# Lookup and pair products of a recommendation model: low tables moved to VectorE, lookups spread among transpositions, and the output written as a row

## The chip, the cores and the metric

The kernel runs on one core of a Trainium2 chip. The metric is device time in microseconds. The figure for a kernel is the median of several runs; durations inside a run come from one profiled execution.

## The reference

For 2048 samples, 26 categorical ids each pick a row of 128 numbers from one of 26 tables (one of 125,000 rows, nine of 12,500, four of 1,250, twelve of 1,000). With the sample's dense row of 128 these make 27 vectors. The kernel computes all dot products between them and feeds a small network:

```python
e = jnp.stack([tbl_0[ids[:, 0]], ..., tbl_25[ids[:, 25]]], axis=1)
sd = jnp.einsum('bfd,bd->bf', e, dense)
ss = jnp.einsum('bfd,bgd->bfg', e, e)
z = jnp.concatenate([dense, sd, ss[:, iu, ju]], axis=1)
h = jnp.concatenate([z, dense], axis=1)
h = jnp.maximum(h @ W_top1 + b_top1, 0.0)
h = jnp.maximum(h @ W_top2 + b_top2, 0.0)
y = h @ W_top3
```

W_top1 is 607 x 512, W_top2 512 x 256, W_top3 256 x 1. All is float32.

## The kernel before

The 2048 samples are 16 tiles of 128, worked on in 8 steps of two tiles (even tile a, odd tile b). Three sources fill `vec`, which holds the 27 vectors of each sample with the feature number in the partitions; it has three slots, one a tile.

- **Gathered rows.** GpSimd issues one indirect DMA for each tile and feature (L337), in batches of four (`BATCH[k]`, k = 0 to 3), 16 a tile. The first two tiles have an extra batch k = 4 (`NB`), in the buffer of `h2` (named h in the trace). TensorE transposes a batch into a PSUM bank (L400), ScalarE copies the bank to `vec` (L579). Batch k of tile n goes to the row buffer of tile n - 2, so GpSimd waits for that tile's transposition.
- **Lookups.** Ten tables of 1000 rows are kept in SBUF, split in `tab_hi` (rounded to fp32r) and `tab_lo` (the rest). For lookup x of step i TensorE spreads the ids of a pair of tables over all partitions (L362, `ps_id`), VectorE makes two one-hot blocks by comparison (L776), and TensorE multiplies them with both parts of the table: 16 matmuls of 256 columns (L387, L388). Two lookups share a bank, a "pair", which ScalarE copies to `vec` (L589, or L594 where the slots are not neighbours). There are two one-hot buffers and one `ps_id`, so the lookups go hand in hand with VectorE. In step 0 only six tables are looked up (the extra batches stand in for four).
- **The dense tile.** TensorE transposes it (L408), ScalarE copies it to `dense_t` (L600) and to `vec` (two copies, L602).

When a tile's vectors are there, TensorE forms the Gram matrix of each sample, in four quarters of 32 matmuls of 26 columns (L423; plain fp32, which the trace records as two instructions each, x64 a quarter). ScalarE and VectorE copy it to `gram` (L260), and SP moves eight blocks of it by DMA to `z`, in `zh_lo`. ScalarE and VectorE split `z` in high and low parts (`split_z`, L634, L643, L805, L808), and layers one, two and three follow one and two steps later (L442, L472, L482), in fp32r, three matmuls for each product of the first two. Layer three takes `h2` as the stationary side and one column of weights, so the result is one column for each tile (four matmuls a step, plain fp32, eight records). ScalarE gathers the columns in `y` (L629); at the very end TensorE transposes `y` (L564), ScalarE copies it to `y_t` (L756) and SP writes it out.

The transposed batches, pairs and dense tiles share three PSUM banks. `copy_order` writes down by hand the order in which TensorE begins them (BEGUN) and ScalarE ends its copies (DONE); `place_items` picks the bank that is free first, and `begin_item` (L365) waits for the copy that frees it. The order of TensorE's instructions is written out in `first_half` and `second_half`, that of ScalarE and VectorE in the lists at the ends of their blocks.

At the start SP loads the ten tables into six staging buffers (which lie in `gram` and in `vec`), ScalarE rounds each (`split_high`, L570), and the low part is subtracted, by VectorE for tables 0 to 5 (L784) and by GpSimd for tables 6 to 9, between the gathers of tile 0 and those of tile 1:

```python
if n == 0:
    for x in range(NX0, NX):
        pool.wait_ge(s_hi, x + 1)
        nc.gpsimd.tensor_sub(tab_lo[...], staged[...], tab_hi[...])
```

The pair (1, 0) and the first Gram copy wait for all of them, since they overwrite staging buffers. The weights come in seven loads through the two halves of `wraw` (L665) and are split by ScalarE (L649, L654) and VectorE (L818, L823), after one sum of two parts of W_top1 (`add_w1`, L814).

At the end (the last tile's Gram products, L744 to L756) ScalarE issues two of the block moves itself (L748), then does layer two's relu of step 6, `y` of step 6, and the splits, relu and copies of step 7.

## Time and profile before

| | |
|---|---|
| median of 3 runs | 406.11 us (406.05 to 406.36) |
| the profiled execution | 404.68 us, of it 402.7 us span |
| mean granted TensorE clock | 0.959 of full speed |
| TensorE matmuls | 340.2 us busy, 84% of the span |
| VectorE | 250.8 us, 62% |
| ScalarE | 193.6 us, 48% |
| GpSimd | 266.3 us, 66% |
| DMA | 29.65 MB |

In rows of the trace PE is TensorE's matmuls, PEld its weight loads, DVE VectorE, ACT ScalarE, POOL GpSimd, SP SyncE; ACTq is the issuing of DMAs in ScalarE's queue. Times are us from the start of the span; a row's second number is the duration of the group, and behind an arrow stands what ended the idle time before it. Matmuls are pipelined, so two that follow each other at 0.12 us each show 0.28 us. x64 counts the instructions of a merged row. L numbers are lines of the kernel.

### The profile page before, as it was taken

The numbers are of one execution on the slowest core, as the hardware profiler recorded it, in microseconds if no ns is written. First come the engines' busy times: TensorE is split into PE (matmuls) and PEld (weight loads), VectorE is DVE, ScalarE is ACT, GpSimd is POOL, SyncE is SP. The second block draws the span as 40 slices with busy tenths as digits, with TensorE's granted clock in tenths as the row PEclk, the third lists the DMA queues.
The fourth block names the chain that finished last, engine by engine and source line by source line (L and its number), as shares of the span: only waits on it lengthen the run. The fifth ranks groups of instructions, "written<-read, shape, count | busy, mean of one in ns | idle before, by whom it ended". The sixth has DMA issues, their size and how long they took to land.

```text
span 402.7 us, 13904 instructions
## 1 busy us (share of the span) xinstructions
PE 340.2 (84%) x6271; PEld 316.3 (79%) x6271; DVE 250.8 (62%) x265; ACT 193.6 (48%) x302; POOL 266.3 (66%) x278
## 2 busy tenths in 40 slices
PE   0967284987999999989999989988999999977566
PEld 0856274977999899988988888988989898867565
DVE  3895373677866785678658776677657875633211
ACT  4466145273445464464636444555527364556222
POOL 5789777777777777777777777777777777300000
PEclk9999587898999999999999999999999999999968
DMA  8992135222122322232132212231222222110110
GB/s 210 239 220 66 42 112 152 55 70 65 54 75 64 76 55 63 73 80 55 54 82 67 69 54 72 64 82 55 61 78 71 63 55 80 43 21 4 23 20 1
DMA packets 21719, 29.65 MB, mean 74 GB/s; under 512 B 6753, under 2 KB 15487, under 8 KB 21661
## 3 DMA queue, kind: packets, MB, share of 16 engines
q0 software_dynamic: 8544, 17.36, 16.0%
q1 hardware_dynamic: 11737, 9.53, 10.0%
q10 hardware_dynamic: 1379, 1.88, 1.5%
q8 instruction: 49, 0.80, 0.8%
q14 instruction: 10, 0.07, 0.1%
HBM read 25.60 MB, written 0.01 MB: 64 GB/s over the span
## 4 chain that ended last, share of the span: by engine, by line
PE 68%; POOL 16%; issue 7%; ACT 4%; DVE 3%; DMA 1%; ACTq 1%
PE ps_t L387 15%; PE ps_t L388 14%; POOL rows L337 12%; PE ps_g L423 11%; PE ps_g L442 10%; PE ps_g L472 6%; PE ps_t L400 6%; POOL tab_lo L344 2%; PE ps_g L482 2%; POOL h L337 2%; DVE onehot L776 2%; PE ps_id L362 2%; PE ps_t L455 1%; ACT vec L589 1%; ACT vec L594 1%
## 5 line engine op out<-in xcount | busy, mean ns | idle before, releaser
L337 POOL DMA_INDIRECT rows<-in_tbl,ids_all x256 | 246.8, 964 | 79.6 <-issue 75.7
L776 DVE TENSOR_TENSOR onehot<-ps_id,entry_f 125x1024 fp32r<-125x1024 f32 x152 | 179.3, 1219 | 61.4 <-PE ps_t L388 39.2
L387 PE MATMUL ps_t<-onehot,tab_hi 125*128 125x256 f32 x608 | 162.0, 300 | 15.5 <-DVE onehot L776 11.1
L388 PE MATMUL ps_t<-onehot,tab_lo 125*128 125x256 f32 x608 | 155.8, 289 | 0.0
L387 PEld LDWEIGHTS ps_t<-onehot,tab_hi 125*128 125x128 f32 x608 | 120.1, 198 | 20.7 <-issue 10.2
L388 PEld LDWEIGHTS ps_t<-onehot,tab_lo 125*128 125x128 f32 x608 | 120.5, 198 | 1.6
L579 ACT COPY vec<-ps_t 128x512 f32<-128x512 f32 (+1 forms) x84 | 81.1, 1018 | 46.3 <-PE ps_t L400 44.6
L423 PE MATMUL ps_g<-vec 128*26 128x26 f32 x4096 | 53.0, 192 | 8.5 <-issue 4.4
L423 PEld LDWEIGHTS ps_g<-vec 128*26 128x26 f32 x4096 | 43.9, 104 | 19.5 <-issue 10.5
L400 PE MATMUL ps_t<-ident,rows 128*128 128x128 f32 x256 | 41.5, 285 | 16.4 <-DMA rows<-in_tbl,ids_all 15.4
L260 ACT COPY gram<-ps_g 26x832 f32<-26x832 f32 x32 | 27.0, 843 | 58.1 <-PE ps_g L423 57.9
L589 ACT COPY vec<-ps_t 128x512 f32<-128x512 f32 x23 | 27.5, 1198 | 40.2 <-PE ps_t L388 40.1
L400 PEld LDWEIGHTS ps_t<-ident,rows 128*128 128x128 f32 x256 | 28.7, 142 | 19.2 <-DMA rows<-in_tbl,ids_all 16.6
L260 DVE COPY gram<-ps_g 26x832 f32<-26x832 f32 x32 | 32.8, 1024 | 9.6 <-PE ps_g L423 9.1
L442 PE MATMUL ps_g<-zh_hi,w_hi 128*128 128x256 f32 x112 | 32.7, 292 | 2.6 <-ACT gram L260 1.6
L442 PE MATMUL ps_g<-zh_hi,w_lo 128*128 128x256 f32 x112 | 31.7, 283 | 0.0
L442 PE MATMUL ps_g<-zh_lo,w_hi 128*128 128x256 f32 x112 | 31.7, 283 | 0.0
L594 ACT COPY vec<-ps_t 128x256 f32<-128x256 f32 x30 | 17.9, 715 | 22.7 <-PE ps_t L388 21.4
L799 DVE SCALAR_TENSOR_TENSOR zh_lo<-ps_g,zh_hi 128x256 fp32r<-128x256 f32 x28 | 11.2, 420 | 26.3 <-ACT zh_hi L617 26.3
L351 POOL DMA_DIRECT2D zh_lo<-gram x3 | 1.8, 608 | 34.3 <-DVE gram L260 34.3
L442 PEld LDWEIGHTS ps_g<-zh_hi,w_hi 128*128 128x128 f32 x112 | 21.4, 191 | 3.6 <-ACT gram L260 3.2
L442 PEld LDWEIGHTS ps_g<-zh_lo,w_hi 128*128 128x128 f32 x112 | 21.4, 191 | 0.0
(69 smaller groups left out, 294.5 us busy)
## 6 DMA issues: line engine op xcount, KB each, us to landing
rows<-in_tbl,ids_all POOLq DMA_INDIRECT x256
gram<-in_tbl SPq DMA_DIRECT2D x6, 448.0 KB
vec<-in_tbl SPq DMA_DIRECT2D x4, 448.0 KB
wraw<-in_W_top ACTq DMA_DIRECT2D x7, 256.0 KB
zh_lo<-gram SPq DMA_DIRECT2D x32, 36.0 KB
rows_d<-in_r_dense_features SPq DMA_DIRECT2D x32, 32.0 KB
zh_lo<-gram SPq DMA_DIRECT2D x16, 31.5 KB
zh_lo<-gram SPq DMA_DIRECT2D x15, 28.0 KB
```

The source lines that it names most:

```text
L260: last = copy(gram[64 * t:64 * t + F, :, q * JJ:(q + 1) * JJ].rearrange("v c (b g) -> v c b g", b=2), ps_g[t][32 * q:32 * q + F, :, 0:GROU ...
L337: pool.indirect_dma_start(out=row_buffer(n, k)[:, slot, :], out_offset=None, in_=tables[f], in_offset=bass.IndirectOffsetOnAxis(ap=ids_all ...
L387: nc.tensor.matmul(o, tab_hi[0:PK, x, b, :], onehot[0:PK, part, k, :], start=(b == 0), stop=False)
L388: last = nc.tensor.matmul(o, tab_lo[0:PK, x, b, :], onehot[0:PK, part, k, :], start=False, stop=(b == NK - 1))
L400: last = nc.tensor.transpose(ps_t[BANK[item]][:, slot, :], row_buffer(n, k)[:, slot, :], ident[:])
L423: last = nc.tensor.matmul(ps_g[n % TS][32 * q:32 * q + F, g // GROUPS, (g % GROUPS) * F:(g % GROUPS + 1) * F], at[:, s, 1:V], at[:, s, 0:F ...
L442: last = nc.tensor.matmul(h1_out(i, n), w[:, c, cols], x[:, c, :], start=(c == 0 and w is w1_hi and x is zh_hi), stop=(c == 1 and w is w1_lo))
L472: last = nc.tensor.matmul(h2_out(n), w[:, c, cols], x[:, H1AT[c], :], start=(c == 0 and w is w2_hi and x is zh_hi), stop=(c == H1C - 1 and ...
L579: last = nc.scalar.copy(vec[:, n % NSLOT, :, 1 + f:2 + f + step * (count - 1):step] .rearrange("p s f -> p f s"), bank[:, at:at + count, :])
L589: last = nc.scalar.copy(vec[:, a:a + 2].rearrange("p t s v -> p (t s) v")[:, :, 1 + f:2 + f + step:step] .rearrange("p s f -> p f s"), ban ...
L594: last = nc.scalar.copy(vec[:, slot, :, 1 + f:2 + f + step:step].rearrange("p s f -> p f s"), bank[:].rearrange("p (f t) s -> p f t s", f= ...
L776: last = nc.vector.tensor_tensor(onehot[0:PK, part], ps_id[0:PK, x % 2:x % 2 + 1, :].broadcast_to((PK, HK, SB)), entry_f[0:PK, part * HK:( ...
```

## The change

Five things are changed:

1. The four low tables that GpSimd made are made by VectorE, between the one-hots of step 1. GpSimd's queue then has only gathers up to the end. ScalarE's `split_high` of tables 3 to 7 comes earlier.
2. In step 0's second half TensorE does the Gram products of tile 0 in two lumps and lookups 0 to 6 of step 1 between the transpositions of tile 1 (before: lookups 0 to 3); step 1's first half then has lookups 7, 8 and 9, with the last ahead of tile 2's last two batches. The splits of the weights move back accordingly, those of W_top2 into step 1's second half.
3. In every step the dense tile is transposed and copied right behind the even tile's first batch, not its third; SP loads it ahead of the block moves.
4. Layer three has the weights as the stationary side and `h2` as the moving one, so its result is one row of 256 samples. ScalarE copies it to a row `y` (in `wraw`) and issues its DMA in each step. The transposition and the copy `y_t` at the end are gone.
5. The end: all Gram products of tile 15 come ahead of the second half of layer two of step 6; the dense chunk of layer one of step 7 comes ahead of layer three of step 6; the halves of step 7's layer two go to different banks, and each has its own relu wait.

The orders of banks in `copy_order` follow. The diff, without the lines that only rename semaphores and repeat orders:

```diff
+        elif i == 1:
+            begun += [("pair", i, 4), ("rows", a, 0), ("dense", i, 0), ("rows", a, 1), ("rows", a, 2), ("rows", a, 3)]
+            done += [("rows", a, 0), ("dense", i, 0), ("rows", a, 1), ("pair", i, 4), ("rows", a, 2), ("rows", a, 3)]
         else:
-            begun += [("pair", i, 2), ("rows", a, 0), ("pair", i, 3), ("rows", a, 1), ("rows", a, 2), ("dense", i, 0),
+            begun += [("pair", i, 2), ("rows", a, 0), ("dense", i, 0), ("pair", i, 3), ("rows", a, 1), ("rows", a, 2),
                       ("pair", i, 4), ("rows", a, 3)]
-            done += [("pair", i, 2), ("rows", a, 0), ("rows", a, 1), ("pair", i, 3), ("rows", a, 2), ("dense", i, 0),
+            done += [("pair", i, 2), ("rows", a, 0), ("dense", i, 0), ("rows", a, 1), ("pair", i, 3), ("rows", a, 2),
                      ("rows", a, 3), ("pair", i, 4)]
-        begun += [("pair", i + 1, 0)] * more + [("rows", b, 0), ("rows", b, 1)] + [("pair", i + 1, 1)] * more
-        begun += [("rows", b, 2), ("rows", b, 3)] + [("rows", b, NB)] * (i == 0)
-        done += [("rows", b, 0)] + [("pair", i + 1, 0)] * more + [("rows", b, 1)] + [("pair", i + 1, 1)] * more
-        done += [("rows", b, 2), ("rows", b, 3)] + [("rows", b, NB)] * (i == 0)
+        if i == 0:
+            begun += [("pair", 1, 0), ("pair", 1, 1), ("rows", b, 0), ("rows", b, 1), ("pair", 1, 2), ("rows", b, 2),
+                      ("rows", b, 3), ("pair", 1, 3), ("rows", b, NB)]
+            done += [("pair", 1, 0), ("rows", b, 0), ("pair", 1, 1), ("rows", b, 1), ("rows", b, 2), ("pair", 1, 2),
+                     ("rows", b, 3), ("rows", b, NB), ("pair", 1, 3)]
+        else:
+            begun += [("pair", i + 1, 0)] * more + [("rows", b, 0), ("rows", b, 1)] + [("pair", i + 1, 1)] * more
+            begun += [("rows", b, 2), ("rows", b, 3)]
+            done += [("rows", b, 0)] + [("pair", i + 1, 0)] * more + [("rows", b, 1)] + [("pair", i + 1, 1)] * more
+            done += [("rows", b, 2), ("rows", b, 3)]
...
-        y = sb("y", [P, NT])
-        y_t = sb("y_t", [NT, P])
+        y = wraw[0:1, 0, 0:SB]
...
-        def h2_out(n):
-            return ps_g[0][:, 0, n * SB:(n + 1) * SB]
-
-        y_out = ps_g[0][:, 1, 0:2]
+        def h2_out(i, n):
+            return ps_g[n if i == NS - 1 else 0][:, 0, n * SB:(n + 1) * SB]
+
+        y_out = ps_g[0][0:1, 1, 0:SB]
 
...
             for i in range(NS):
+                if i + 1 < NS:
+                    load_dense(i + 1)
                 sp.wait_ge(s_gact, TS * i + 1)
                 sp.wait_ge(s_gdve, TS * i + 1)
                 if i >= 1:
                     sp.wait_ge(s_h1, i * H1C)
                 move_pairs(TS * i, (1, 2))
                 if i + 1 < NS:
-                    load_dense(i + 1)
...
-            sp.wait_ge(s_yready, 1)
-            sp.dma_start(out.rearrange("(q n j) o -> n q (j o)", q=Q, n=NT), y_t[:].rearrange("n (q j) -> n q j", q=Q)
-                         ).then_inc(s_out, 16)
-            sp.wait_ge(s_out, 16)
...
-                if n == 0:
-                    for x in range(NX0, NX):
-                        pool.wait_ge(s_hi, x + 1)
-                        nc.gpsimd.tensor_sub(tab_lo[0:PK, x].rearrange("p k d -> p (k d)"), staged[x % NSTAGE][0:PK],
-                                             tab_hi[0:PK, x].rearrange("p k d -> p (k d)").bitcast(fp32)
-                                             ).then_inc(s_lopool, 1)
...
+                elif n == 1:
+                    pe.wait_ge(s_gact, NT)
+                    pe.wait_ge(s_gdve, NT)
...
             def layer_three(i):
-                pe.wait_ge(s_h2act, i + 1)
-                for half in range(TS):
-                    for c in range(N2 // P):
-                        last = nc.tensor.matmul(y_out[:, half:half + 1], h2[:, c, half * P:(half + 1) * P],
-                                                w3s[:, c:c + 1], start=(c == 0), stop=(c == N2 // P - 1))
+                pe.wait_ge(s_h2act, (i + 1) * N2 // P)
+                for c in range(N2 // P):
+                    last = nc.tensor.matmul(y_out, w3s[:, c:c + 1], h2[:, c, :], start=(c == 0), stop=(c == N2 // P - 1))
                 last.then_inc(s_y, 1)
 
...
+                if i == 1:
+                    lookup(i, 7)
+                    gram_products(odd, 0)
+                    lookup(i, 8)
+                    gram_products(odd, 1)
+                    transposes(n, 0)
+                    transpose_dense(i)
+                    gram_products(odd, 2)
+                    gram_products(odd, 3)
+                    transposes(n, 1)
+                    lookup(i, 9)
+                    transposes(n, 2)
+                    transposes(n, 3)
+                    return
                 lookup(i, 4)
                 gram_products(odd, 0)
                 lookup(i, 5)
                 gram_products(odd, 1)
                 transposes(n, 0)
+                transpose_dense(i)
                 gram_products(odd, 2)
-                if i >= 2:
-                    layer_two(i - 2, 0)
+                layer_two(i - 2, 0)
                 lookup(i, 6)
                 gram_products(odd, 3)
                 transposes(n, 1)
-                if i >= 2:
-                    layer_two(i - 2, 1)
+                layer_two(i - 2, 1)
                 lookup(i, 7)
                 transposes(n, 2)
-                transpose_dense(i)
                 lookup(i, 8)
                 transposes(n, 3)
-                if i >= 2:
-                    layer_three(i - 2)
+                layer_three(i - 2)
                 lookup(i, 9)
 
             def second_half(i):
                 even, n = TS * i, TS * i + 1
+                if i == 0:
+                    lookup(1, 0)
+                    gram_products(even, 0)
+                    gram_products(even, 1)
+                    lookup(1, 1)
+                    gram_products(even, 2)
+                    gram_products(even, 3)
+                    lookup(1, 2)
+                    transposes(n, 0)
+                    lookup(1, 3)
+                    transposes(n, 1)
+                    lookup(1, 4)
+                    transposes(n, 2)
+                    lookup(1, 5)
+                    transposes(n, 3)
+                    lookup(1, 6)
+                    transposes(n, NB)
+                    return
                 lookup(i + 1, 0)
                 gram_products(even, 0)
                 transposes(n, 0)
                 gram_products(even, 3)
                 transposes(n, 1)
                 lookup(i + 1, 2)
...
             layer_two(NS - 2, 0)
-            gram_products(NT - 1, 0)
-            gram_products(NT - 1, 1)
+            for part in range(NG):
+                gram_products(NT - 1, part)
             layer_two(NS - 2, 1)
-            gram_products(NT - 1, 2)
-            gram_products(NT - 1, 3)
+            layer_one_last(ZORDER[0])
             layer_three(NS - 2)
-            for c in ZORDER:
+            for c in ZORDER[1:]:
                 layer_one_last(c)
             pe.wait_ge(s_ycopy, NS - 1)
             for n in range(N2 // P):
                 layer_two(NS - 1, n)
             layer_three(NS - 1)
-            pe.wait_ge(s_ycopy, NS)
-            nc.tensor.transpose(ps_g[1][0:NT, 0, 0:P], y[:], ident[:]).then_inc(s_yt, 1)
 
...
             def relu_two(i):
-                act.wait_ge(s_h2, i + 1)
                 if i >= 1:
                     act.wait_ge(s_y, i)
                 for n in range(N2 // P):
-                    last = nc.scalar.activation(h2[:, n, :], h2_out(n), ACT.Relu, bias=b2s[:, n:n + 1])
-                last.then_inc(s_h2act, 1)
+                    act.wait_ge(s_h2, i * N2 // P + (n + 1 if i == NS - 1 else N2 // P))
+                    nc.scalar.activation(h2[:, n, :], h2_out(i, n), ACT.Relu, bias=b2s[:, n:n + 1]).then_inc(s_h2act, 1)
 
             def copy_y(i):
                 act.wait_ge(s_y, i + 1)
-                nc.scalar.copy(y[:, TS * i:TS * i + TS], y_out).then_inc(s_ycopy, 1)
+                if i >= 1:
+                    act.wait_ge(s_out, 16 * i)
+                nc.scalar.copy(y, y_out).then_inc(s_ycopy, 1)
+                act.wait_ge(s_ycopy, i + 1)
+                act.dma_start(out.rearrange("(q n j) o -> o n q j", q=Q, n=NT)[:, TS * i:TS * (i + 1)],
+                              y.rearrange("o (t q j) -> o t q j", t=TS, q=Q)).then_inc(s_out, 16)
+
+            def split_dense(i):
+                if i >= 1:
+                    act.wait_ge(s_h2, i * N2 // P)
+                nc.scalar.copy(zh_hi[:, 0, :], dense_t[:, i % 2]).then_inc(s_zhi, 1)
 
             def split_z(i):
-                if i >= 1:
-                    act.wait_ge(s_h2, i)
-                nc.scalar.copy(zh_hi[:, 0, :], dense_t[:, i % 2]).then_inc(s_zhi, 1)
                 for c in ZORDER[1:]:
...
             act.wait_ge(s_ident, 1)
             nc.scalar.copy(pick[:], ident[:, 0:NS * NPX]).then_inc(s_pick, 1)
-            for x in range(3):
+            act.wait_ge(s_idf, 2)
+            for x in range(5):
                 split_high(x)
             copy_item("pair", 0, 0)
             copy_item("rows", 0, 0)
-            split_high(3)
-            split_high(4)
+            split_high(5)
+            split_high(6)
             copy_item("rows", 0, 1)
             copy_item("pair", 0, 1)
-            split_high(5)
+            split_high(7)
+            load_w(0)
+            load_w(1)
             copy_item("rows", 0, 2)
             copy_item("dense", 0, 0)
-            split_high(6)
-            split_high(7)
+            split_high(8)
             copy_item("rows", 0, 3)
             copy_item("pair", 0, 2)
-            split_high(8)
             split_high(9)
             copy_item("rows", 0, NB)
-            act.wait_ge(s_idf, 2)
-            load_w(0)
-            load_w(1)
-            for i in range(NS):
+            gram_out(0)
+            copy_item("pair", 1, 0)
+            copy_item("rows", 1, 0)
+            copy_item("pair", 1, 1)
+            copy_item("rows", 1, 1)
+            split_w1(0)
+            load_w(2)
+            load_w(3)
+            copy_item("rows", 1, 2)
+            copy_item("pair", 1, 2)
+            copy_item("rows", 1, 3)
+            split_w1(1)
+            copy_item("rows", 1, NB)
+            load_w(4)
+            copy_item("pair", 1, 3)
+            for i in range(1, NS):
                 a, b = TS * i, TS * i + 1
-                if i >= 1:
+                if i == 1:
+                    copy_item("rows", a, 0)
+                    copy_item("dense", i, 0)
+                    gram_out(a - 1)
+                    split_w1(2)
+                    copy_item("rows", a, 1)
+                    load_w(5)
+                    split_w1(3)
+                    copy_item("pair", i, 4)
+                    load_w(6)
+                    copy_item("rows", a, 2)
+                    copy_item("rows", a, 3)
+                else:
                     copy_item("pair", i, 2)
                     copy_item("rows", a, 0)
+                    copy_item("dense", i, 0)
                     gram_out(a - 1)
                     copy_item("rows", a, 1)
-                    if i >= 2:
-                        relu_two(i - 2)
+                    relu_two(i - 2)
                     copy_item("pair", i, 3)
                     copy_item("rows", a, 2)
-                    copy_item("dense", i, 0)
                     copy_item("rows", a, 3)
-                    if i >= 2:
-                        copy_y(i - 2)
-                    if i == 1:
-                        split_w2(0)
-                        split_w2(1)
+                    copy_y(i - 2)
                     copy_item("pair", i, 4)
                 copy_item("rows", b, 0)
-                if i >= 1:
-                    split_z(i - 1)
-                else:
-                    split_w1(0)
-                    load_w(2)
-                    load_w(3)
+                split_dense(i - 1)
+                split_z(i - 1)
                 gram_out(a)
...
+            split_dense(NS - 1)
             relu_two(NS - 2)
             copy_y(NS - 2)
             split_z(NS - 1)
             relu_one(NS - 1, (0, 1, 2, 3))
             relu_two(NS - 1)
             copy_y(NS - 1)
-            act.wait_ge(s_yt, 1)
-            nc.scalar.copy(y_t[:], ps_g[1][0:NT, 0, 0:P]).then_inc(s_yready, 1)
 
...
+            split_low(6)
             make_onehot(1, 0)
+            split_low(7)
+            split_low(8)
+            make_onehot(1, 1)
+            split_low(9)
+            make_onehot(1, 2)
+            gram_out(0)
+            make_onehot(1, 3)
             add_w1()
-            for i in range(NS):
-                if i >= 1:
+            make_onehot(1, 4)
+            split_w1(0)
+            make_onehot(1, 5)
+            make_onehot(1, 6)
+            split_w1(1)
+            make_onehot(1, 7)
+            for i in range(1, NS):
+                if i >= 2:
                     make_onehot(i, 5)
                     make_onehot(i, 6)
                     make_onehot(i, 7)
                     gram_out(TS * i - 1)
                     make_onehot(i, 8)
                     make_onehot(i, 9)
-                    if i == 1:
-                        split_w2(0)
-                        split_w2(1)
-                    make_onehot(i + 1, 0)
+                else:
+                    make_onehot(i, 8)
+                    make_onehot(i, 9)
+                    gram_out(TS * i - 1)
+                    split_w1(2)
+                    split_w1(3)
+                make_onehot(i + 1, 0)
...
```

## Rows read from the trace of the kernel before

**Rows 1.** The page's slices: granted clock in tenths, 40 slices of 10.07 us
```profile
PEclk9999587898999999999999999999999999999968
```
**Rows 2.** Waits of the matmul queue, whole span: us in total, times, longest
```profile
PE ps_t L400 <- DMA rows<-in_tbl,ids_all: 15.4, 6, 8.8
PE ps_t L387 <- DVE onehot L776: 11.1, 9, 5.0
...
PE ps_t L387 <- ACT vec L589: 2.4, 4, 0.6
```
**Rows 3.** Busy time by stretch: length, PE, PEld, DVE, ACT, POOL, clock, DMA share, GB/s
```profile
225.00:270.00 45.00, 42.45 (x798) 39.68 (x797) 31.10 (x33) 22.72 (x34) 34.11 (x36) 1.00 0.25 66
```
**Rows 4.** Timeline of TensorE, start of the kernel
```profile
47.87 1.12 PE L400 MATMUL ps_t<-ident,rows 128*128 128x128 f32 x4 [8.78 <-DMA rows<-in_tbl,ids_all]
...
87.97 0.65 PE L400 MATMUL ps_t<-ident,rows 128*128 128x128 f32 x4 [0.96 <-DMA rows<-in_tbl,ids_all]
...
92.90 0.35 PE L387 MATMUL ps_t<-onehot,tab_hi 125*128 125x256 f32 x1 [2.14 <-DVE onehot L776]
...
97.00 0.65 PE L400 MATMUL ps_t<-ident,rows 128*128 128x128 f32 x4
```
**Rows 5.** Timeline of GpSimd: gather issues
```profile
11.51 1.84 POOL L337 DMA_INDIRECT rows<-in_tbl,ids_all  x1 [0.30 <-issue]
...
30.84 0.94 POOL L337 DMA_INDIRECT h<-in_tbl,ids_all  x1 [0.30 <-issue]
...
41.34 1.23 POOL L337 DMA_INDIRECT rows<-in_tbl,ids_all  x1 [0.16 <-issue]
...
84.21 0.94 POOL L337 DMA_INDIRECT rows<-in_tbl,ids_all  x1 [0.30 <-issue]
...
89.20 0.94 POOL L337 DMA_INDIRECT rows<-in_tbl,ids_all  x1 [0.31 <-issue]
```
**Rows 6.** Timeline of VectorE, start of the kernel
```profile
11.32 1.21 DVE L784 TENSOR_TENSOR tab_lo<-gram,tab_hi 125x1024 fp32r<-125x1024 f32 x1
...
30.76 1.23 DVE L776 TENSOR_TENSOR onehot<-ps_id,entry_f 125x1024 fp32r<-125x1024 f32 x1 [0.48 <-PE ps_t L388]
...
38.08 3.66 DVE L814 TENSOR_TENSOR wraw<-wraw 128x512 f32<-128x512 f32 x1 [2.46 <-DMA wraw<-in_W_top]
...
55.55 2.06 DVE L260 COPY gram<-ps_g 26x832 f32<-26x832 f32 x2 [0.71 <-PE ps_g L423]
```
**Rows 7.** Timelines of TensorE, VectorE and ScalarE in steps 2 and 7
```profile
125.08 0.73 PE L423 MATMUL ps_g<-vec 128*26 128x26 f32 x64
125.75 0.66 PE L400 MATMUL ps_t<-ident,rows 128*128 128x128 f32 x4
...
129.05 2.35 DVE L776 TENSOR_TENSOR onehot<-ps_id,entry_f 125x1024 fp32r<-125x1024 f32 x2 [0.37 <-PE ps_id L362]
...
131.23 0.39 PE L387 MATMUL ps_t<-onehot,tab_hi 125*128 125x256 f32 x1 [0.61 <-ACT vec L589]
...
136.91 1.21 ACT L589 COPY vec<-ps_t 128x512 f32<-128x512 f32 x1 [1.82 <-PE ps_t L388]
...
351.20 0.39 PE L387 MATMUL ps_t<-onehot,tab_hi 125*128 125x256 f32 x1 [0.61 <-ACT vec L594]
```
**Rows 8.** Chain that ended last (first row), then timelines of ScalarE and TensorE, the end
```profile
380.97 1.69 ACTq L748
...
384.49 1.86 PE L482 MATMUL ps_g<-w3s,h 128*128 128x1 f32 x8 [5.70 <-ACT h L624]
...
387.46 0.55 PE L455 MATMUL ps_t<-zh_hi,w_hi 128*128 128x256 f32 x1 [1.10 <-DVE zh_lo L805]
...
390.16 0.36 PE L455 MATMUL ps_t<-zh_hi,w_hi 128*128 128x256 f32 x1
...
394.66 0.35 PE L472 MATMUL ps_g<-zh_hi,w_hi 128*128 128x256 f32 x1
...
400.61 0.25 ACT L756 COPY y_t<-ps_g 16x128 f32<-16x128 f32 x1 [0.37 <-PE ps_g L564]
```

76 lines of the change are left out of this document (26 added, 50 removed).

## The prediction

> **What bounds the kernel now.** I read four views, in this order. First the granted clock over the page's slices [rows 1]: TensorE had full speed (2.4 GHz) nearly throughout, except from about 40 to 100 us and in the last two slices. Then the waits of the matmul queue [rows 2]: 15.4 us for gathered rows, 11.1 us for one-hots, and waits of 0.6 us for ScalarE's copy of a pair, one a step. The view by stretches [rows 3] says what holds in between: from 225 to 270 us TensorE was busy 42.45 of 45 us, GpSimd 34.11, VectorE 31.10, ScalarE 22.72. So TensorE is the bound of the steady state. GpSimd issued 36 gathers there, one per 1.25 us, which is 20 us for a tile of 16, while a step of two tiles takes 44.0 us (lookup 8 at 131.23 and, five steps on, at 351.20 [rows 7]). What can be won cheaply lies before 100 us and after 378 us.
>
> The timeline of TensorE [rows 4] shows the start. Tile 1's first batch of transpositions waits 8.78 us for its rows, up to 47.87. Tile 2's last batch at 87.97 is again released by its gather, step 2's first lookup at 92.90 waits 2.14 us for a one-hot. At 97.00 tile 3's first batch finds its rows there. So up to 88 us the gather queue sets the pace. In that queue [rows 5] the last gather of tile 0 starts at 30.84 and the first of tile 1 at 41.34. Between them stand the four GpSimd subtractions for `tab_lo` (L344), which the change removes.
>
> **Start: low tables on VectorE.** Without L344 the first gather of tile 1 follows at the usual distance, at 30.84 + 1.25 = 32.09: 9.25 us earlier, for everything behind it in GpSimd's queue. Its other wait there (tile 1's extra batch, for tile 0's) is met long before.
>
> Something is paid back. VectorE does four more subtractions of 1.21 us with both inputs in SBUF, now beside tile 1's gathers. The gather issue that began at 11.51, while VectorE subtracted from 11.32 to 12.53 [rows 5, 6], took 1.84 us instead of 0.94. The six issues near tile 0's six subtractions were between 0 and 1.02 us too long, 3.2 us together, 0.53 each. The other way round, `add_w1` took 3.66 us beside a GpSimd subtraction (38.08 in [rows 6]). I charge 4 x 0.53 = 2.1 us; the bounds are 0 and 4 x 1.02 = 4.1. Net the queue comes 7.15 us earlier.
>
> The Trainium skill ("SBUF — State Buffer", section "Who interferes with whom") has `tensor_tensor` with two SBUF inputs contend with GpSimd's reads, but infers that descriptor generation is spared, since it needs the write interface. By that the repayment would be nil and the sum 2.1 us better; the row at 11.51 speaks against it.
>
> Tile 2's last batch then comes at 87.97 - 7.15 = 80.8. In the old order lookup 9 and the wait for a one-hot stood between it and step 2's first lookup. Now lookup 9 is ahead of the last two batches, so step 2 begins at 80.8 + 0.6 = 81.4. If the clock falls again, its lookup is 16 matmuls at the 0.225 us of half clock (12 from 387.46 to 390.16 [rows 8]), 3.6 us, and a gram quarter 0.8: TensorE is ready for tile 3's first batch at 85.8. The last gather of that batch is issued from 89.20 to 90.14 now and would land 2.8 us later (as the one at 84.21, ended at 85.15, for 87.97): 92.95 - 7.15 = 85.8 too. So the row at 97.00 moves to 85.8, **11.2 us** earlier, whether the clock falls or not. From there the order of step 1 is the old one, and GpSimd, with 40 us of work a step against 44, gains distance again. Bounds: 13.2 with no repayment, 9.2 with the full one.
>
> Is TensorE there in time? VectorE is free at 32.0 (its last one-hot of step 0, [rows 6]). It must then make ten lookups' one-hots of 2 x 1.23 us (24.6), four subtractions (4.9), a gram copy (2.1), `add_w1` and two `w_lo` at half the columns of a table (0.6 each), and hand `ps_id` over five times at some 0.5: 36, so 68. TensorE's ten lookups of 16 matmuls at 0.125 us (36 from 390.16 to 394.66 [rows 8]) are 20 us, its eight gram quarters 6, nine batches 5: as long. Lookup 9 and the third batch must be done by 80.8; so the cover is about 10 us. Beyond it each microsecond would count.
>
> ScalarE casts tables 3 and 4 ahead of tile 0's first copies; if these come late, the copies slip under waits of TensorE for gathers. Weights are loaded and split later, but due only at layer one, 15 us after the last of them. SP: the load of the next dense tile stands ahead of the block moves, behind the transposition of the dense tile before, which now comes sooner. All three at zero, bounds 0 and 1 us.
>
> **Each step: the dense tile earlier.** In steps 2 to 7 lookup 8 waits 0.61 us for a bank that ScalarE still holds, right behind the dense transpositions (131.23, 351.20 [rows 7]). With the dense tile beside batch 0 its three copies are gone from there, and lookup 8 is bounded by its one-hot, begun at 129.05 and half done at 130.3. I take 0.55 x 6 = **3.3 us**, bounds 0 and 3.6.
>
> **Output as a row.** Layer three's four matmuls of one column (eight records) become two of 256 columns of plain fp32, which no row shows. From below: two 256-column matmuls at 0.125, 0.25 us. From above, the nearest in type, a gram quarter: 32 fp32 matmuls of 26 columns, four side by side, from 125.08 to 125.75 [rows 7]. That is 208 columns in 0.67 us, so 1.65 us for 512, but with 32 weight loads in it against two here. I take the middle, 0.95, against 0.8 for the old eight records (1.6 at half clock, 384.49 [rows 8]): **0.15 us lost** in each of six steps, 0.9. Bounds per step: -0.6 and +0.8. The Trainium skill ("FP8 and Floating Point Precision", section "TensorE Precision Notes") counts four passes for true fp32; with 0.125 us a pass that is 1.0 us, as an estimate by that page, and the sum would be 0.3 us worse.
>
> On ScalarE the copy grows by some 0.25 us (256 elements for 2), and the issue of a DMA is added, between nothing and the 1.69 us of the longer of the two issues that begin at 380.97 [rows 8]. ScalarE idles 1.82 us before its next copy [rows 7], which covers even the high end. GpSimd's queue isn't touched.
>
> **The end** [rows 8]. Layer two's second half now follows all gram products, which end 1.6 us sooner; so do the gram copies and ScalarE's two DMA issues (to 381.9 instead of 383.5). The dense split follows, then its 12 matmuls at half clock, 382.8 to 385.5, layer three at half clock 387.4, the row's copy and issue 388.3, cast and subtraction of the next chunk 389.0, where TensorE stood at 390.16 before: 1.2 us. The gap ahead can hold the clock down for some 7 matmuls more (0.75 us). Behind: one relu goes beside matmuls (0.4), the transposition and the copy at 400.61 go (0.7), the last row copy costs 0.25 more: 0.85. Sum 1.2 - 0.75 + 0.85 = **1.3 us**, bounds -1.5 and 3.
>
> **Sum.** 11.2 + 3.3 - 0.9 + 1.3 = 14.9 us off the span of 402.7: 387.8. The profiled execution took 404.68 us and becomes 389.8. The median of the runs, 406.11, is 1.4 above it: 391.2.
>
> **Rivals.**
> **A, the subtractions don't hold up the gathers** (they fall between two issues, or as the page has it): 2.1 us less, 389.1. For: two of the six cost 0 and 0.1. Against: the mean. 0.15.
> **B, the dense move wins nothing**, as the one-hot or another bank makes lookup 8 wait: 394.5. For: the one-hot is ready only 0.9 us before 131.23. 0.14.
> **C, VectorE is the bound of the start**: its chain reaches past the cover of 10 us, say by 5: 396.2. For: it takes over work while one-hots already cost 11.1 us of waits [rows 2]. Against: the sum of 36 us. 0.10.
> **D, the row form runs at the gram products' pace a column**: 0.7 us more in six steps and 1 at the end, 396.4. For: that row. Against: its many weight loads. 0.08.
> **E, the change doesn't do what it says**: weight and block traffic stretches the landing of the earlier gathers, so that nothing is won before 97.00 but the place of lookup 9 (4.3 us): 398.1. Against: no landing after 30 us is seen to take longer than some 3 us. 0.04.
> **F, slower**: the DMA issue from one partition in ScalarE's queue, ahead of lookup 9's copy, for which the next gram products wait. An issue of d us costs 6 (d - 1.6) in the steps and 2 (d - 0.4) at the end; it decides from d = 3.2. At d = 5 that is 29.6 against 14.9: 420.8. Against: the longest issue shown is 1.69 us. 0.02.
>
> **How the numbers follow.** The forecast has 0.46, no net change 0.01. The range takes in the forecast's bounds, A with what it gains if layer three is cheap (386.4), B, and the nearer part of C and D: up to 395.6. A measurement of this kernel can tell 0.2%, 0.8 us, from no change; faster beyond it in all cases but F and that one: 0.97, within 0.01, slower 0.02.
>
> **What would show it.** Right: tile 1's first gather at about 32; gather issues of up to 2 us near VectorE's `tab_lo`; tile 2's last batch waiting for its gather at about 81 and tile 3's first at about 86; no waits of 0.6 us in lookup 8; layer three in some 0.95 us at full clock. Wrong: waits for one-hots or copies between 60 and 80 us that outlast the gathers, gram products waiting behind the row's DMA issue, waits for rows that go on past 100 us, or lookup 8 waiting for something new.

## The result, and the profile after

The changed kernel takes 395.05 us (median of 4 runs, 394.91 to 396.28); the kernel before took 406.24 us in the same comparison. The ratio is 0.972 (0.969 to 0.976): 11.2 us faster, where 14.9 were forecast. The profiled execution took 396.28 us with a span of 394.4, so the two traces differ by 8.3 us in span. That of before lies 1.4 us under its median, that of after 1.2 above. Timed again, in more rounds, both kernels spread over some 4 us from run to run, so a microsecond in a single trace has to be seen twice.

The waits of the matmul queue, whole span (us in total, times, longest; the lines of the changed file are other numbers: L394 is the transposition of rows, L381 a lookup, L417 the gram products, L449 the last layer one):

```profile
PE ps_t L394 <- DMA rows<-in_tbl,ids_all: 11.5, 5, 3.5
PE ps_t L381 <- DVE onehot L805: 11.0, 11, 5.2
PE ps_g L417 <- issue: 5.5, 8, 2.3
...
PE ps_t L449 <- DVE zh_lo L834: 3.4, 1, 3.4
PE ps_t L449 <- DVE zh_lo L837: 2.2, 1, 2.2
```

Against [rows 2] the wait for gathered rows has shrunk from 15.4 to 11.5 us, and its longest piece from 8.8 to 3.5. The waits of lookups for ScalarE's copy are gone altogether. At the end the waits of 5.70 and 1.10 us [rows 8] have given way to two others, of 3.4 and 2.2 us (L449), and "issue", a gap for which the trace names no releaser, has a piece of 2.3 us.

The timeline of TensorE around the end of tile 2 and the start of tile 3, to be held against [rows 4]:

```profile
72.38 0.66 PE L394 MATMUL ps_t<-ident,rows 128*128 128x128 f32 x4 [0.27 <-DMA rows<-in_tbl,ids_all]
...
78.34 1.12 PE L394 MATMUL ps_t<-ident,rows 128*128 128x128 f32 x4 [3.18 <-DMA rows<-in_tbl,ids_all]
...
82.66 1.12 PE L394 MATMUL ps_t<-ident,rows 128*128 128x128 f32 x4 [3.20 <-DMA rows<-in_tbl,ids_all]
...
88.14 0.66 PE L394 MATMUL ps_t<-ident,rows 128*128 128x128 f32 x4
```

Tile 2's last batch has moved from 87.97 to 82.66, still released by its gather. Tile 3's first batch has moved from 97.00 to 88.14, 8.9 us earlier.

GpSimd's gather issues and VectorE's subtractions at the same time (L813 is `tab_lo`):

```profile
33.19 0.94 POOL L339 DMA_INDIRECT rows<-in_tbl,ids_all  x1 [0.30 <-issue]
34.43 1.77 POOL L339 DMA_INDIRECT rows<-in_tbl,ids_all  x1 [0.30 <-issue]
36.51 0.94 POOL L339 DMA_INDIRECT rows<-in_tbl,ids_all  x1 [0.30 <-issue]
37.76 1.84 POOL L339 DMA_INDIRECT rows<-in_tbl,ids_all  x1 [0.30 <-issue]
...
42.40 1.74 POOL L339 DMA_INDIRECT rows<-in_tbl,ids_all  x1 [0.30 <-issue]
```

```profile
34.17 1.22 DVE L813 TENSOR_TENSOR tab_lo<-gram,tab_hi 125x1024 fp32r<-125x1024 f32 x1
...
37.57 2.35 DVE L813 TENSOR_TENSOR tab_lo<-gram,tab_hi 125x1024 fp32r<-125x1024 f32 x2
...
42.10 1.22 DVE L813 TENSOR_TENSOR tab_lo<-vec,tab_hi 125x1024 fp32r<-125x1024 f32 x1
```

The first gather of tile 1 starts at 33.19 instead of 41.34. Each issue that begins during a subtraction ends 0.8 us after that subtraction: 34.17 + 1.22 = 35.39, and the issue ends at 36.20; 42.10 + 1.22 = 43.32, and it ends at 44.14. Of two subtractions back to back, from 37.57, the issue waits out the first alone (38.79, end 39.60). So each of these gather issues is held until the running subtraction ends, and takes another 0.8 of its 0.94 us from there.

The end, ScalarE's timeline, against [rows 8]:

```profile
371.45 1.84 ACTq L778 DMA_DIRECT2D zh_lo<-gram  x2
373.34 0.40 ACT L654 CAST zh_hi<-dense_t 128x256 fp32r<-128x256 f32 x1 [2.29 <-issue]
373.77 0.84 ACT L640 ACTIVATE h<-ps_g,b2s 128x256 f32<-128x256 f32 x2
...
378.70 0.36 ACT L646 COPY wraw<-ps_g 1x256 f32<-1x256 f32 x1 [4.09 <-PE ps_g L477]
379.09 0.71 ACTq L648 DMA_DIRECT2D out_y<-wraw  x1
379.97 1.02 ACT L665 CAST zh_hi<-zh_lo 128x256 fp32r<-128x256 f32 x3 [0.91 <-ACT wraw L646]
```

ScalarE waits 4.09 us for layer three of step 6, then copies the row and issues its DMA, and only then casts the last chunks of z. TensorE goes on at 380.89, after a wait of 2.2 us (the second L449 wait above).

From landmarks in both traces the 8.3 us divide as follows. Tile 3's first batch: 8.9 us earlier. From there to the layer three that stands in step 2: 36.7 us before, 36.1 after, 0.6 won. From it to the one that stands in step 7, five steps (133.69 to 353.66 before, 124.28 to 342.54 after): 1.7 won. From there to tile 15's last batch: 17.4 us before, 19.8 after, **2.4 lost**. From there to the end of the span: 31.7 before, 32.1 after, 0.4 lost.

### The profile page after: what moved, and what is told of

It is laid out like the page before. It is cut to its first block, busy times and chain, and to the rows that moved or that the text cites. A ratio compares the mean times of both kernels' runs of the same rounds, so it can differ in the third digit from the quotient of the medians.

```text
span 394.4 us, 13853 instructions
## 1 busy us (share of the span) xinstructions
PE 345.5 (88%) x6238; PEld 313.5 (79%) x6238; DVE 251.8 (64%) x269; ACT 195.6 (50%) x301; POOL 260.9 (66%) x274
## 4 chain that ended last, share of the span: by engine, by line
PE 72%; POOL 15%; issue 7%; DVE 2%; ACT 1%; DMA 1%; ACTq 1%
PE ps_t L381 16%; PE ps_t L382 14%; POOL rows L339 13%; PE ps_g L417 11%; PE ps_g L436 11%; PE ps_t L394 7%; PE ps_g L469 6%; PE ps_g L477 2%; POOL h L339 2%; PE ps_t L449 2%; PE ps_id L358 2%; DVE onehot L805 2%; DMA ids_all<-in_ids 1%; DMA rows<-in_tbl,ids_all 1%; DVE gram L265 1%
## 5 line engine op out<-in xcount | busy, mean ns | idle before, releaser
L339 POOL DMA_INDIRECT rows<-in_tbl,ids_all x256 | 250.8, 980 | 79.7 <-issue 77.1
L381 PE MATMUL ps_t<-onehot,tab_hi 125*128 125x256 f32 x608 | 161.7, 299 | 11.2 <-DVE onehot L805 11.0
L381 PEld LDWEIGHTS ps_t<-onehot,tab_hi 125*128 125x128 f32 x608 | 119.2, 196 | 19.8 <-issue 12.4
L417 PE MATMUL ps_g<-vec 128*26 128x26 f32 x4096 | 54.8, 192 | 8.5 <-issue 5.5
L417 PEld LDWEIGHTS ps_g<-vec 128*26 128x26 f32 x4096 | 44.8, 103 | 20.3 <-issue 11.5
L394 PE MATMUL ps_t<-ident,rows 128*128 128x128 f32 x256 | 41.9, 288 | 11.5 <-DMA rows<-in_tbl,ids_all 11.5
L394 PEld LDWEIGHTS ps_t<-ident,rows 128*128 128x128 f32 x256 | 29.5, 145 | 13.9 <-DMA rows<-in_tbl,ids_all 12.6
L436 PE MATMUL ps_g<-zh_hi,w_lo 128*128 128x256 f32 x112 | 32.1, 287 | 0.0
L828 DVE SCALAR_TENSOR_TENSOR zh_lo<-ps_g,zh_hi 128x256 fp32r<-128x256 f32 x28 | 11.2, 420 | 24.4 <-ACT zh_hi L633 24.4
L436 PEld LDWEIGHTS ps_g<-zh_hi,w_lo 128*128 128x128 f32 x112 | 22.0, 196 | 0.0
```

The source lines that it names most:

```text
L339: pool.indirect_dma_start(out=row_buffer(n, k)[:, slot, :], out_offset=None, in_=tables[f], in_offset=bass.IndirectOffsetOnAxis(ap=ids_all ...
L381: nc.tensor.matmul(o, tab_hi[0:PK, x, b, :], onehot[0:PK, part, k, :], start=(b == 0), stop=False)
L394: last = nc.tensor.transpose(ps_t[BANK[item]][:, slot, :], row_buffer(n, k)[:, slot, :], ident[:])
L417: last = nc.tensor.matmul(ps_g[n % TS][32 * q:32 * q + F, g // GROUPS, (g % GROUPS) * F:(g % GROUPS + 1) * F], at[:, s, 1:V], at[:, s, 0:F ...
L436: last = nc.tensor.matmul(h1_out(i, n), w[:, c, cols], x[:, c, :], start=(c == 0 and w is w1_hi and x is zh_hi), stop=(c == 1 and w is w1_lo))
```

## The experiments

Each kernel is the changed one with one edit, unless it says otherwise. All were timed in five rounds; ratios are to the kernel before, which ran in the same comparison (405.9 us).

**The changed kernel once more.** No edit.

> The changed kernel once more, beside the three others. Theory (the gather queue is held up by every subtraction of two SBUF inputs, and the rest of the missing gain lies at the end): the same time as the first result, 0.972 of the kernel before, and again gather issues of about 1.8 us beside each of the ten tab_lo subtractions. Rival (the first profile was an unlucky one, by 1 us or more): the first gather of tile 1 at about 32.1 instead of 33.19, and tile 3's first batch nearer to 85.8.

Measured: 395.61 us, 0.973 (0.969 to 0.977). In its profile the first gather of tile 1 starts at 32.05 and tile 3's first batch is at 87.05. In tile 0 five subtractions held up a gather here and six in the first trace, which makes 1.1 us. So part of both readings holds: the collisions are always there, their number varies. The gap without a releaser among the gram products of step 7 is 2.0 us here, 2.3 in the first trace, and the clock falls behind it in both. By the same landmarks the 9.7 us of span that this trace is shorter than that of before divide into 9.95, 0.5 and 2.0 won, **3.4 lost** in step 7, and 0.6 won from tile 15's last batch on (31.1 us against 31.7). The end differs between the two traces by the clock: behind the wait of 2.2 us, 15 matmuls of layer one ran at half clock in the first, one in this. This run is the reference for the rest.

**Subtractions in four pieces.**

```diff
-                nc.vector.tensor_sub(tab_lo[0:PK, x]..., staged[x % NSTAGE][0:PK], tab_hi[0:PK, x]...).then_inc(s_lo, 1)
+                for h in range(4):
+                    cols = slice(h * NK * D // 4, (h + 1) * NK * D // 4)
+                    last = nc.vector.tensor_sub(tab_lo[0:PK, x]...[:, cols], staged[x % NSTAGE][0:PK, cols],
+                                                tab_hi[0:PK, x]...[:, cols])
+                last.then_inc(s_lo, 1)
```

> Each tab_lo subtraction on VectorE is done in four pieces of 256 columns. If a gather issue waits for the running VectorE instruction with two SBUF inputs to end, it can now wait 0.35 us at most for one piece, so the ten collisions (about 7 us together in the profile of the changed kernel) shrink to some 2 us, tile 2's last batch comes 3 to 5 us earlier and the kernel is 3 to 4 us faster than the changed one. If it waits for as long as VectorE has subtractions queued, or if what slows the issue is something else that runs at that time, the gather issues stay at about 1.8 us and the time is the same within 1 us.

Measured: 393.10 us, 0.969 (0.965 to 0.973), 2.5 us under the reference; the intervals overlap a little. Its GpSimd timeline, from the first gather of tile 1 on:

```profile
29.60 0.94 POOL L339 DMA_INDIRECT rows<-in_tbl,ids_all  x1 [0.30 <-issue]
30.85 1.47 POOL L339 DMA_INDIRECT rows<-in_tbl,ids_all  x1 [0.30 <-issue]
32.62 0.95 POOL L339 DMA_INDIRECT rows<-in_tbl,ids_all  x1 [0.30 <-issue]
```

That gather starts at 29.60, and tile 3's first batch is at 82.07, 5 us ahead of the reference. The time of tile 0's and tile 1's issues above 0.94 us each adds up to 2.0 us, against 6.8 in the reference and 7.7 in the first trace. That is as expected; the expectation that an issue waits only for the piece that runs isn't quite borne out. VectorE's row of the time of the issue at 30.85:

```profile
30.08 1.41 DVE L815 TENSOR_TENSOR tab_lo<-gram,tab_hi 125x256 fp32r<-125x256 f32 x4
```

The third of these four pieces, which ran when the issue began, ended at 31.16; the issue ends at 32.32, 0.83 us after the end of the fourth (31.49). In the three traces with pieces 25 issues were held, 20 until the running piece ended and 5 until the last of the row did, once for 2.05 us in all. Of the 5 us some 1.5 were given back at the end, where the clock stayed at half for longer in that trace.

**The four moved subtractions left out** (their low parts are zero, so the output lacks that part of four tables).

```diff
+            for x in range(NX0, NX):
+                nc.vector.memset(tab_lo[0:PK, x]..., 0.0).then_inc(s_pad, 1)
...
                 dve.wait_ge(s_hi, x + 1)
+                if x >= NX0:
+                    nc.vector.memset(tab_lo[0:PK, x, 0, 0:1].bitcast(fp32), 0.0).then_inc(s_lo, 1)
+                    return
```

> The four moved subtractions (tables 6 to 9) are left out: their low parts are zero, set by four memsets before the first table arrives, so the output lacks that part of the lookups. A one-column memset stands for each. Theory (each moved subtraction holds up a gather): the gathers of tile 1 lose only the 0.45 us beside add_w1 instead of 2.4 to 3.2 us, tile 3's first batch comes 2 to 3 us before the changed kernel's 87.1 to 88.1 us, and the kernel is about 2.5 us faster than the changed one. Rival (VectorE's chain of one-hots bounds the start): it is faster by the same amount, but the waits before 88 us are then for one-hots, and the gather issues are not shorter.

Measured: 393.77 us, 0.975 (0.971 to 0.978), 1.8 us under the reference; the intervals overlap, so by time alone it isn't clear. The trace is: in the stretch from 33.05 to 45.55 us all eleven gather issues take 0.94 or 0.95 us, where the changed kernel has 1.77, 1.84 and 1.74. Tile 1's issues lose 0.3 us together, against 3.0 and 3.2. Tile 3's first batch is at 86.10, only 1.0 us ahead of the reference where 2 to 3 was expected, as tile 0's issues lost 0.85 us more than there and some later ones another 0.5. Tile 2's last batch still waits for its gather (5.11 us, up to 80.65), so the start isn't bounded by VectorE's chain.

**GpSimd makes the four low tables again.** The loop of L344 is back behind tile 0's gathers, with its own semaphore, and the four `split_low` of VectorE are gone.

```diff
+                if n == 0:
+                    for x in range(NX0, NX):
+                        pool.wait_ge(s_hi, x + 1)
+                        nc.gpsimd.tensor_sub(tab_lo[0:PK, x]..., staged[x % NSTAGE][0:PK], tab_hi[0:PK, x]...)
```

> GpSimd makes the four low tables again, between tile 0's and tile 1's gathers; all else as changed. Theory (the gather queue bounds the start): tile 1's first gather at about 41.5, tile 2's last batch 6 us later than in the changed kernel, 5 to 6.5 us slower than it. Rival (the order of the lookups, not the queue, brought the gain of the start): within 2 us of the changed kernel.

Measured: 402.64 us, 0.993 (0.990 to 0.996), 7.0 us over the reference. The first gather of tile 1 is at 41.50, tile 3's first batch at 93.71, 6.7 us later than in the reference. So the gather queue is what the start hangs on. Against the kernel before (405.8 us), the other four parts together gain 3.2 us without the first.

**The kernel before with the first part alone.** GpSimd's four subtractions out, in VectorE's list:

```diff
                 make_onehot(0, x)
+            split_low(6)
             make_onehot(1, 0)
+            split_low(7)
+            split_low(8)
+            split_low(9)
```

> The kernel before with the first part of the change alone: VectorE makes the four low tables, the lookups stay where they were. Theory (the gather queue bounds the start up to tile 2's last batch, and the place of lookup 9 behind it is worth some 4 us more): tile 2's last batch 6 us earlier than before the change, still 4.9 us from there to step 2's first lookup, 5.5 to 6.5 us faster than the kernel before. Rival (without the spread lookups TensorE isn't ready for the earlier rows): waits for one-hots take the place of those for rows, under 4 us faster.

Measured: 396.76 us, 0.977 (0.973 to 0.982), 9.1 us under the kernel before, more than either side expected, and 1.2 us over the whole change, with intervals that overlap. So most of the gain of the change is its first part; what the other four add to it can't be told from nothing by these times. TensorE's timeline:

```profile
80.17 0.66 PE L392 MATMUL ps_t<-ident,rows 128*128 128x128 f32 x4 [0.96 <-DMA rows<-in_tbl,ids_all]
...
85.10 0.55 PE L379 MATMUL ps_t<-onehot,tab_hi 125*128 125x256 f32 x1 [2.14 <-DVE onehot L768]
...
89.32 0.66 PE L392 MATMUL ps_t<-ident,rows 128*128 128x128 f32 x4
```

Tile 2's last batch comes at 80.17, 7.8 us earlier than in [rows 4], and the 4.9 us from there to step 2's first lookup are unchanged, as expected. This part alone moves tile 3's first batch by 7.7 us; the spread lookups of the full change bring 1.2 to 2.3 us more. With GpSimd's subtractions in place the new order brought 3.3 us there (the run before). The five steps from layer three to layer three, whose order is that of before in this kernel, take 218.0 us, 2.0 less than in the trace of before (219.97) and as long as in the two of the changed kernel (218.3 and 218.0). So the 1.7 and 2.0 us that were won there can't be credited to the change.

**The dense tile behind the third batch again** (steps 2 to 7).

```diff
                 transposes(n, 0)
-                transpose_dense(i)
                 gram_products(odd, 2)
...
                 transposes(n, 2)
+                transpose_dense(i)
                 lookup(i, 8)
```

> In steps 2 to 7 the dense tile is transposed and copied behind the third batch again. Theory: lookup 8 waits 0.6 us for ScalarE in each of six steps again; the kernel is 3 to 4 us slower than the changed one. Rival (the early dense tile gains nothing, as another wait takes its place): within 1 us of it.

Measured: 396.91 us, 0.976 (0.973 to 0.979), 1.3 us over the reference, short of the 3 to 4 expected. The intervals overlap, so the time doesn't decide. In the trace the stretch from the dense transpositions to what follows is 1.00 us a step instead of 0.31, so the wait is back. Three smaller things change with it: the transpositions ahead of lookup 8, with its wait for the first half of its one-hot, take 0.44 us instead of 0.62, lookup 8 itself 2.02 instead of 2.09 (it had waited for the second half), and the first batch 0.58 instead of 0.49. Net, the move is worth 0.5 us a step by these parts. The whole step is only 0.2 us longer (43.78 against 43.59 us): the gram products take 6.7 to 7.3 us a step and the lookups 21.2 to 21.5 in traces of one and the same order of steps, and this is more than the effect.

**The last splits ahead of the copy of y.**

```diff
             relu_two(NS - 2)
-            copy_y(NS - 2)
             split_z(NS - 1)
+            copy_y(NS - 2)
```

> At the end ScalarE splits the last z chunks before it copies y of step 6 and issues its DMA. Theory (that copy and issue hold up layer one of the last step by a gap of 2.2 us, and the gap costs another 1.4 us by the lowered clock): 2.5 to 3.6 us faster than the changed kernel, no wait before the second chunk. Rival (the z blocks land no earlier than that, or the clock stays low anyway): under 1 us.

Measured: 390.80 us, 0.964 (0.961 to 0.968), 4.8 us under the reference. ScalarE's timeline:

```profile
371.45 0.84 ACT L640 ACTIVATE h<-ps_g,b2s 128x256 f32<-128x256 f32 x2
373.38 1.33 ACT L665 CAST zh_hi<-zh_lo 128x256 fp32r<-128x256 f32 x3 [1.09 <-issue]
376.11 0.36 ACT L646 COPY wraw<-ps_g 1x256 f32<-1x256 f32 x1 [1.39 <-PE ps_g L477]
```

The casts now run while TensorE is in layer one's dense chunk and layer three, and nothing waits behind them. From tile 15's last batch to the end of the span it is 28.0 us, against 31.1 in the reference and 32.1 in the first trace: 3.1 to 4.1 us, about what was expected. Of the 3.1 us against the reference, 2.3 lie between the start of layer three and the second chunk, and 0.7 in the dense chunk ahead of it, which had more matmuls at half clock in the reference (9 against 4).

**The end in the old order.**

```diff
             gram_products(NT - 1, 0)
             gram_products(NT - 1, 1)
             layer_two(NS - 2, 1)
             gram_products(NT - 1, 2)
             gram_products(NT - 1, 3)
             layer_three(NS - 2)
             for c in ZORDER:
                 layer_one_last(c)
...
             relu_two(NS - 2)
             copy_y(NS - 2)
             split_dense(NS - 1)
             split_z(NS - 1)
```

> The end in the order of before: layer two's second half between the last gram quarters, the dense chunk and its split behind layer three and the copy of y; the row output and the two banks stay. Theory (the new order gained little, as ScalarE's copy and DMA issue of y stand ahead of the last splits in both): 0 to 1.5 us slower than the changed kernel. Rival (the new order made TensorE's clock fall a second time and so cost time): up to 1.5 us faster.

Measured: 394.70 us, 0.975 (0.971 to 0.979), 0.9 us under the reference, which is not distinguishable from it. The stretch at the end is 31.6 us, between the two traces of the changed kernel. The new order alone gains nothing that can be measured.

**Layer three in columns** (the transposition, `y_t` and SP's write are back as well).

```diff
-                for c in range(N2 // P):
-                    last = nc.tensor.matmul(y_out, w3s[:, c:c + 1], h2[:, c, :], ...)
+                for half in range(TS):
+                    for c in range(N2 // P):
+                        last = nc.tensor.matmul(y_out[:, half:half + 1], h2[:, c, half * P:(half + 1) * P], w3s[:, c:c + 1], ...)
```

> Layer three as before the change (h2 stationary, one column a tile, transposed, copied and written by SP at the end), all else as changed. Theory: 0.14 us a step less on TensorE in six steps, 0.8 us; at the end the row copy and its DMA issue no longer stand between layer three and the last splits (0.9 us), while the transposition and the copy come back (0.7 us): together 1 us faster to 0.5 us slower than the changed kernel. Rival (the row form is worth more, as the prediction's end has it): over 1 us slower.

Measured: 390.30 us, 0.963 (0.959 to 0.967), 5.3 us under the reference. Neither side expected that much. TensorE's waits in step 7's second half, in this kernel:

```profile
PE ps_g L442 <- ACT gram L268: 1.6, 1, 1.6
PE ps_g L423 <- issue: 1.5, 1, 1.5
PE ps_g L423 <- ACT vec L620: 1.3, 1, 1.3
```

and in the reference:

```profile
PE ps_g L417 <- issue: 2.0, 1, 2.0
PE ps_g L436 <- ACT gram L265: 1.6, 1, 1.6
PE ps_g L417 <- ACT vec L610: 1.3, 1, 1.3
```

Only the gap without a releaser differs, 2.0 against 1.5 us. But what follows it differs more. This is the reference's layer one behind that gap, by the view of busy times (length, PE, PEld, DVE, ACT, POOL, granted clock, DMA share, GB/s), and the same layer in the kernel before:

```profile
353.00:358.30 5.30, 5.27 (x25) 5.30 (x26) 0.42 (x1) 1.15 (x2) 0.00 (x0) 0.50 0.02 3
```

```profile
364.70:367.70 3.00, 2.94 (x24) 2.97 (x25) 0.42 (x1) 1.19 (x2) 0.00 (x0) 1.00 0.00 0
```

The same 24 matmuls take 5.3 us at a granted clock of 0.50 and 3.0 us at 1.00; in `columns` they take 2.95. This is 2.3 us of the difference. The rest is 0.14 us a step in layer three (0.95 against 0.81), and gram products and lookups each shorter by 0.2 us a step, which is within what they vary in other traces. From tile 15's last batch on, in turn, this trace is 1.7 us longer than the reference. Little of that is the two copies and the transposition that are back: from the last layer three to the end of the span it is 3.7 us against 3.5. More of it lies in layer one, where 13 matmuls behind a wait of 1.1 us ran at half clock, against one.

**Row form, with as many instructions as the columns.**

```diff
+                for c in range(N2 // P):
+                    last = nc.tensor.matmul(ps_g[0][0:1, 1, 511:512], w3s[:, c:c + 1], h2[:, c, 0:1], ...)
                 last.then_inc(s_y, 1)
```

> The changed kernel with two more matmuls of one column behind the two of layer three, into PSUM that nothing reads, so that TensorE's queue has as many instructions as with columns. Theory (where the instruction stream is cut decides how long TensorE waits, with no releaser, among the gram products of step 7): that gap is 1.5 us as with columns and not 2.0 to 2.3, the clock stays up in layer one behind it, and the kernel is 1 to 3 us faster than the changed one. Rival (the gap comes from something else in the row form): the gap stays at 2 us or more, layer one behind it runs at half clock, and the kernel is 0 to 2 us slower.

Measured: 394.72 us, 0.973 (0.970 to 0.976), 0.9 us under the reference, not distinguishable. Its trace did what the theory says: the gap is 1.56 us, and the layer behind it runs at full clock (2.95 us):

```profile
352.70:355.65 2.95, 2.93 (x24) 2.95 (x25) 0.42 (x1) 1.16 (x2) 0.00 (x0) 1.00 0.00 0
```

Layer three itself takes 1.04 us. The gain in time is under the 1 to 3 us expected. The last run bears on this too.

**Both remedies, row form.** Pieces and early splits together.

> The changed kernel with the tab_lo subtractions in four pieces and, at the end, the last splits ahead of the copy of y. Theory (the two losses are independent: collisions at the start, the copy and DMA issue at the end): 2.5 + 4.8 = 7.3 us faster than the changed kernel by the two single runs, 387 to 389.5 us. Rival (one run of the two was a lucky draw of the spread of 2 us): slower than 390 us.

Measured: 388.52 us, 0.958 (0.955 to 0.961), 7.1 us under the reference, as the two add up to.

**Both remedies, columns.**

> As quarters_end, but with layer three in columns as before the change. Theory (the row form costs 0.14 us a step, and a longer gap and a lowered clock in step 7, some 3 us there; its own cost at the end no longer matters, since the splits come first): 2 to 4 us faster than quarters_end, about 385 us. Rival (the columns run was fast for another reason): within 1 us of quarters_end.

Measured: 388.31 us, 0.957 (0.954 to 0.961), the same as with rows, where 2 to 4 us less were expected. The waits above one microsecond in its step 7:

```profile
344.94 0.72 PE L423 MATMUL ps_g<-vec 128*26 128x26 f32 x63 [2.10 <-issue]
...
347.87 0.55 PE L442 MATMUL ps_g<-zh_hi,w_hi 128*128 128x256 f32 x1 [1.17 <-ACT gram L268]
```

With the very instruction stream of `columns` on TensorE the gap is 2.10 us here, and the clock falls behind it (layer one takes 4.9 us). So the number of instructions alone doesn't decide over the gap, and `row_pad`'s trace was no proof. What the gap depends on stays open, and with it how much of the 5.3 us of `columns` is due to the form of layer three.

These two are faster than both kernels of the comparison, by 17 us than the one before and by 7 than the changed one.

## Why the prediction was right in its direction and short in size

- **The bound of the start.** Right. Tile 2's last batch waits for its gather, and `pool_back` and `only_low` show the queue to be worth 6.7 and 7.7 us at tile 3's first batch. The rival that VectorE's chain takes over (C) and the one that nothing is won before 97.00 (E) are out.
- **The price of the moved subtractions.** The mechanism holds: `nosub` and `quarters` show it. The size was 0.53 us a subtraction; the issues of tile 1 lost 3.0 and 3.2 us in two traces, some 0.45 of it beside the first `w_lo` subtraction of W_top1 (the issue at 54.43 in the first trace), which the sum had left out, so 0.65 each. What the sum left out is that tile 0's own six are not a constant: the first trace has one more full collision than that of before. Rival A is out by the rows above: an issue ends 0.8 us after the subtraction. The Trainium skill ("SBUF — State Buffer", section "Who interferes with whom") infers that `tensor_tensor` with two SBUF inputs spares descriptor generation; the gather issues here, taken whole, were held by it, and which part of an issue is held the traces don't show.
- **Tile 3's first batch: 11.2 us forecast, 8.9 and 9.95 measured.** 1.1 to 0 us of the difference is that collision, 0.5 the larger price. A further 0.5 is a miscount in the prediction: the last gather of tile 2 is the one at 85.46, not that at 84.21, and landings take 1.6 us, not 2.8; tile 3's first batch needs the issue that ends at 91.83. The gathers would have allowed it a little later than the sum said. That lookup 9's new place brings the rest was right in kind: from tile 2's last batch to tile 3's first it is 5.5 us instead of 9.0.
- **Dense tile: 3.3 us forecast, some 3 by the parts of a step and 1.3 in the medians.** The wait of 0.6 us vanished in all steps, but 0.26 us of it turned into waiting for the one-hot, 0.18 ahead of lookup 8 and 0.08 inside it; the prediction had named that bound and priced it at 0.06. The times alone don't rule out rival B, that the move wins nothing; the parts do, for the wait itself.
- **Layer three as a row.** The size came out: 0.95 us at full clock, where 0.95 was forecast, so rival D is out. As this was the middle of two bounds far apart, 0.25 and 1.65, there was luck in it. The Trainium skill ("FP8 and Floating Point Precision", section "TensorE Precision Notes") counts four passes for true fp32, by which the prediction's estimate was 1.0; the trace agrees. The DMA issue took 0.60 to 0.71 us, the first one 1.46, and was hidden in the steps: ScalarE was idle for another 0.4 us behind the first and for 1.0 to 1.3 behind the others. So rival F is out. Whether the price is only this duration stays open: `columns` alone is 5.3 us faster, `columns_quarters_end` no faster than `quarters_end`.
- **The end: 1.3 us forecast, 0.4 lost in the first trace and 0.6 won in the second.** This is the step that failed, together with the next. The row's copy and DMA issue were in the chain and costed at 0.9 us (1.1 measured), and the fallen clock behind the wait at 0.75; it cost 1.4 in the first trace and 0.1 in the second. A gram gap of 1.25 us, where 0.26 had been, took most of the gain of moving the gram products together. `end_split` shows what the order of the split and the copy held back: a wait of 2.2 us, and 3.1 us and more with the clock.
- **Not in the sum:** 2.4 us lost in step 7 in the first trace and 3.4 in the second, from the longer gap among the gram products and the lowered clock in layer one behind it. The slow layer is in all nine other traces of the row form; it is not in `row_pad`'s, nor in `columns`', but in that of the last run.
- **The range.** The time lies in it, 0.5 us below its upper end of 395.6. That end had been set for rivals B, C and D, not for a loss in step 7, so that the range covers the time is in part luck.

## What to carry to other kernels

When GpSimd's queue of gathers is the bound, every VectorE instruction with two SBUF inputs that runs beside it is part of its price, here up to its own length. Cutting ten of them in four pieces each brought the delays from 6.8 us down to 2.0, 2.9 and 3.7 in three traces. At an engine's tail, ask for each instruction whether what stands behind it needs it: a split that stood behind layer three, a copy and a DMA issue of 1.1 us left TensorE a gap of 2.2 us, and in one of two traces the clock fell behind it and cost 1.4 us more. Try each part of a change alone: here the first brought 9.1 of 10.3 us. And a gain of one run need not be that of its edit: the columns gained 5.3 us alone and nothing with the other two edits.

## What the runs showed of the hardware that was not expected

- A gather issue that begins during a subtraction of two SBUF inputs ends 0.81 us (36.20, 39.60) to 0.82 us (44.14) after it, whatever part of it was left, and waits for one of two back to back. With pieces of a quarter the length, 5 of 25 such issues waited on until the last piece of the row had ended.
- The other way round, VectorE's sum `add_w1` (128x512) took 3.66 us beside GpSimd's subtractions [rows 6] and 0.68 us in the changed kernel (at 49.98), where GpSimd only gathers.
- TensorE had gaps of 1.4 to 2.6 us among the small gram matmuls of step 7, the only step without lookups between them, with no releaser in the trace. With a second wait of 1.2 to 1.6 us behind, the clock fell for the layer that follows in the ten traces with gaps of 1.9 to 2.6 us, and stayed up in three with 1.4 to 1.6 (before, `columns`, `row_pad`); in `only_low` it fell after one of 1.4. The cause of the gaps wasn't found.
